# Late gathers two rounds later, and the output stage's own share split between ScalarE and GpSimd, in a five-layer graph network

## The chip, the cores and the metric

The kernel runs on one core of a Trainium2 chip, as one program. Its time is device microseconds from launch to end; the times of the kernel before are 4453.21, 4457.11 and 4452.41 us, so the median is 4453.21 us. Smaller is better. The engines are TensorE (PE, its weight loads PEld), VectorE (DVE), ScalarE (ACT), GpSimd (POOL) and SyncE (SP, which only issues DMAs here). Matrix products go into PSUM; everything else lives in SBUF and in DRAM.

## The reference

A graph with 10000 nodes of 512 features and 20000 edges (5000 random edges, both ways, and a loop at each node), sorted by target. Four blocks follow one another, each on `h = relu(layernorm(x))`, and each adds its result to `x`:

```
L0: three times h = h @ Ws_self[l] + mean_of_neighbours(h) @ Ws_neigh[l] + bs[l], relu between
L1: neigh = mean_of_neighbours(logmap0(h) @ W.T + b);  x += tanh(n) * neigh / n,  n = max(|neigh|, eps)
L2: x += h @ wc + mean over an edge list by source of (h @ wn) + bias
L3: x_l = h @ W_l;  x_r = h @ W_r
    alpha = sum over a head of att * leaky_relu(x_l[src] + x_r[dst]);  softmax over the edges of a target
    x += elu(sum over edges of w * x_l[src] + bias) + h
```

There are eight heads of 64 features in L3. For each target node the softmax contains its own loop, with the node's own `x_l` row and own score.

## The kernel before, in words

Nodes are padded to 10240 and cut into 80 tiles of 128 rows (`N_TILES`), edges into 160 chunks of 128 (`N_CHUNKS`). A sum over neighbours goes in up to 239 steps, one for each pair of an edge chunk and a node tile that meet. A step gathers 128 rows from DRAM by an indirect DMA that GpSimd issues (`gather`, L1249), makes a selection matrix with two ScalarE operations (L1276, L1283), multiplies it with the rows on TensorE (`sum_up`, L1267 and L1268) and adds the PSUM result to the tile on VectorE (L1305).

*How work is ordered.* Each engine has its own program. `staggered(n, steps, early)` writes it: in round i it writes, for each pair (lag, step), the step of index i - lag. So a negative lag is ahead of the round, and the pairs' order in the list is the order inside a round. The engines meet by semaphores; an instruction that waits holds all that stands behind it on its engine.

*The layer with late steps* (mode "exp": it ends L1 and begins L2). The sum before it does the first 160 steps; the other 79 (`LATE`) are done in this layer, beside its dense part. Their rows land in four slots of `w_own`, which is not needed as a weight then (`late_rows`). In round i

- GpSimd issues the gather of step i+6 (it waits for `summed`, until TensorE has done step i+2 and so freed the slot), and then, in rounds that are a multiple of four, the norm's root and a clip (L1133, L1138) and the power -1/2 of the variances (L1126), and copies a bias row into the tile (L1175);
- TensorE turns tile i-15 (L793), multiplies tile i-16 by the weights in twelve products (L609), and does sum step i+2;
- ScalarE takes the high half of the turned tile (L897), makes the hidden rows (L866), takes the high half of the product (L906), squares a finished sum (L844), and makes the selection for later steps (L1276, L1283);
- VectorE scales and adds the kept input (L973), takes the low half of the product (L1041), row statistics (L981, L985, L989 in every fourth round), the low half of the turned tile (L1037), and adds the sum of step i+1 (L1305). In every fourth round it begins with L996, which reads what L1126 wrote.

*The output stage* (`attention_output`, the last 260 us) takes for each tile of nodes the sums over its edges, which earlier stages left in DRAM (`sums_in`, gathered by GpSimd, twelve slots), and adds the node's own loop. Per tile: two coefficients a head from VectorE (made for four tiles at once, L1971 to L1985); `far`, the edges' sum times its coefficient, on VectorE (L1992); `near`, the node's own `x_l` row times its coefficient, on ScalarE, one operation for each of the eight heads with a scalar per row (L1945); then TensorE adds the bias in three products (L1926) and `far` and `near` by products with the identity (L1927, L1928); ScalarE makes -min(x, 0) and its exponential (L1953, L1960); VectorE adds the kept input and ends the tile (L2001, L2008). SyncE loads `left_in` and `rest_in`, six slots each, and stores the result. The lags are: gathers 0, own share 6, far 6, products 7, L1953 8, L1960 9, L2001 10, L2008 and the store 10 to 11. Nothing but the gathers is on GpSimd.

Of the kernel before, what the change touches and what calls it, by code (L numbers as in the profile page):

```python
# [84 lines left out]
def staggered(n, steps, early=0):  # L85


    for i in range(-early, n + max(0, max(lag for lag, _ in steps))):
        for lag, step in steps:
            if 0 <= i - lag < n:  # L90
                step(i - lag)
# [30 lines left out]
def gnn_program(nc, x, src_list, dst_list, Ws_self, Ws_neigh, bs, W1_turned, b1, wc, wn, b2, W_l, W_r, att, b3,  # L122
# [20 lines left out]
    with ctx:  # L143
# [964 lines left out]
        def dense_pool(pool, st, prev):  # L1108
# [68 lines left out]
            if mode == "first":  # L1177
                staggered(N_TILES, [(S + 1, spread)])
            elif mode == "relu":
                if st is stages[SOURCE_PUT]:  # L1180
                    staggered(N_TILES, [(0, put_pairs)])
                if st is stages[SOURCE_STEPS]:
                    tables(0)
            elif mode in ("log", "attn"):
                staggered(N_TILES, [(S + 1, spread)] + ([(H + 2, norm)] if mode == "log" else []) + [(Y, add_rest)]
                          + ([(H, add_rows), (O + 1, weigh)] if mode == "attn" else []))
            else:
                def gather_late(j):
                    if j == 0:
                        pool.wait_ge(*st.at("own_product"))  # L1190
                    if j < LATE:
                        gather(pool, st, j)
                staggered(N_TILES, [(-EARLY, gather_late), (1, norm), (S + 1, spread), (T, clear)], EARLY)

        def Signal_at(st, name, n):
            s = Signal(sem[name])
# [186 lines left out]
        def again(name):  # L1383
# [14 lines left out]
                                    "flow_in", "found", "found_out", "key_made", "keys_row", "leaky", "maxed",  # L1398
                                    "norm", "out_hi", "out_lo", "out_sum", "p_step", "product", "score_out",
                                    "score_turned", "scored", "selected", "squares", "summed", "summed_up",  # L1400
                                    "sums_out", "t_step", "turned", "turned_out", "v_step", "w_hi", "weighed")}
        bias_out = sb("bias_out", [P, D], f32)
        flow = sb("flow", [HALF, 2, N_CHUNKS], f32)
        join = sb("join", [HALF, 2], i32)
# [428 lines left out]
        def attention_output():  # L1833
# [4 lines left out]
            with ExitStack() as local:  # L1838
# [44 lines left out]
                @block.sync  # L1883
                def _(sp):
                    def load_left(t):
                        if t >= LEFT:
                            sp.wait_ge(*done("p_step", t - LEFT + 1))
                        sp.dma_start(left[:, t % LEFT], XL[t * P:(t + 1) * P, :]).then_inc(left_in[t % LEFT].handle, 16)

                    def load_rest(t):  # L1890
                        if t >= REST:
                            sp.wait_ge(*done("out_sum", t - REST + 1))
                        sp.dma_start(rest[:, t % REST], XH[t * P:(t + 1) * P, :]).then_inc(rest_in[t % REST].handle, 16)

                    def stores(t):
                        sp.wait_ge(*done("out_lo", t + 1))
                        sp.dma_start(out[t * P:(t + 1) * P, :], res[:, t % UNROLL]).then_inc(store[t % UNROLL].handle, 16)
                    staggered(N_TILES, [(0, load_left), (3, load_rest), (10, stores)])
                    for s in range(UNROLL):
                        sp.wait_ge(store[s].handle, store[s].after(16 * N_TILES // UNROLL))  # L1900

                @block.gpsimd
                def _(pool):
                    def gathers(t):
                        if t >= ROWS:
                            pool.wait_ge(*done("combined", t - ROWS + 1))
                        if t >= len(got):
                            pool.wait_ge(*landed(got, t - len(got)))
                        pool.indirect_dma_start(out=sums[:, t % ROWS], out_offset=None, in_=AGG_A,  # L1909
                                                in_offset=bass.IndirectOffsetOnAxis(ap=last_d[:, t:t + 1], axis=0),  # L1910
                                                bounds_check=E_PAD, oob_is_err=False).then_inc(got[t % len(got)].handle, 16)

                    staggered(N_TILES, [(0, gathers)])

                @block.tensor
                def _(pe):
                    def mix(t):
                        pe.wait_ge(*done("combined", t + 1))
                        pe.wait_ge(*done("p_step", t + 1))
                        if t >= UNROLL:  # L1920
                            pe.wait_ge(*done("out_lo", t - UNROLL + 1))
                        bank = banks[t % UNROLL][:]
# [10 lines left out]
                def _(act):  # L1933
# [4 lines left out]
                    def own_share(t):  # L1938
                        act.wait_ge(*landed(left_in, t))
                        act.wait_ge(*done("norm", t // UNROLL + 1))  # L1940
                        if t >= UNROLL:
                            act.wait_ge(*done("product", t - UNROLL + 1))  # L1942
                        for h in range(HEADS):
                            one = slice(h * HEAD_DIM, (h + 1) * HEAD_DIM)
                            last = act.activation(near[:, t % UNROLL, one], left[:, t % LEFT, one], ACT.Copy,  # L1945
                                                  scale=coef[:, t // UNROLL % 3, 1, t % UNROLL, h:h + 1])
# [17 lines left out]
                def _(dve):  # L1964
# [11 lines left out]
                    def coefficients(q):  # L1976
                        dve.wait_ge(*done("a_step", q + 1))
                        if q >= 3:
                            dve.wait_ge(*done("p_step", (q - 2) * UNROLL))
                        e, d_ = dif[:, q % 2], den[:, q % 2]  # L1980
                        chain(dve, dve.tensor_tensor(d_, e[:, 0], four(q, D), ALU.mult), v)
                        chain(dve, dve.tensor_tensor(d_, d_, e[:, 1], ALU.add), v)  # L1982
# [79 lines left out]
```

## Time and profile before

| what | value |
|---|---|
| median of three runs | 4453.21 us |
| the profiled execution, whole | 4453.22 us |
| its span, first to last instruction | 4451.1 us |
| TensorE, VectorE, ScalarE, GpSimd busy | 3973.3, 2937.0, 2390.9, 2482.9 us |
| mean granted clock of TensorE | 0.925 |
| L1249 in the layer with late steps | 79 gathers |
| L1945 (own share by head) | 640 operations, 168.2 us busy, 434 ns each |
| L1909 (gather of the output stage) | 80, mean 1080 ns over 72 of them |

Busy time is a sum over the whole program, in which stages with different limits follow each other; what a change in one stage is worth has to be read in that stage. ScalarE's operations overlap: an operation of 434 ns starts less than 434 ns after the one ahead of it, so a rate is read from starts, not from durations. The span is 2.1 us shorter than the execution that it belongs to.

### The profile page before, as it was taken

Reading aid. Unit: us, or ns where it says so; the run is one execution under the profiler, and the core shown is the slowest. Engines: PE = TensorE matmul, PEld = TensorE weight load, DVE = VectorE, ACT = ScalarE, POOL = GpSimd, SP = SyncE. Lnnn points to the kernel's source line nnn. Section 1 sums busy time; section 2 is a strip of 40 time slices with the busy share of each in tenths; the row PEclk is TensorE's granted clock in tenths of the full one; section 3 lists DMA queues with packets and bytes.
Section 4 is the critical chain, followed back from the end, with each engine's and each line's share of the span. In section 5 each row is a group of like instructions: output and inputs, shape, how many; then the busy total and the mean of one; then the engine's idle time right before and its main releaser. Section 6 shows DMA issues by size and latency. Waiting matters only on the chain. (4 is left out here: it accounts for less than half of the span.)

```text
span 4451.1 us, 65045 instructions
## 1 busy us (share of the span) xinstructions
PE 3973.3 (89%) x18443; PEld 1934.2 (43%) x18443; DVE 2937.0 (66%) x4935; ACT 2390.9 (54%) x5748; POOL 2482.9 (56%) x2401
## 2 busy tenths in 40 slices
PE   4699999999999999989967687899899979998698
PEld 3244444554445544434411233444354538666332
DVE  8565677446775457767655777677677756777577
ACT  0155566555663346657755666566434433555499
POOL 0000677765770047755477545477688867777232
PEclk6599999999999999999955799999999986999799
DMA  0398666766667776679854778766655547888598
GB/s 5 117 318 297 213 203 199 173 175 198 204 200 236 262 225 203 197 232 308 264 147 135 225 255 260 231 205 195 184 189 186 188 156 214 269 273 266 204 359 308
DMA packets 492101, 965.59 MB, mean 217 GB/s; under 512 B 98638, under 2 KB 101070, under 8 KB 491747
## 3 DMA queue, kind: packets, MB, share of 16 engines
q1 hardware_dynamic: 358772, 645.06, 43.8%
q0 software_dynamic: 132976, 316.38, 25.2%
q8 instruction: 154, 2.52, 0.2%
q14 instruction: 199, 1.63, 0.1%
HBM read 706.13 MB, written 358.38 MB: 239 GB/s over the span
## 5 line engine op out<-in xcount | busy, mean ns | idle before, releaser
L609 PE MATMUL psum<-w_out,ring 128*128 128x512 f16 x5760 | 1345.5, 384 | 106.5 <-DVE ring L1037 103.3
L1249 POOL DMA_INDIRECT ring<-Z,index_d x799 | 799.6, 1001 | 592.7 <-DMA Z<-ring 317.3
L609 PE MATMUL psum<-w_own,room 128*128 128x512 f16 x3840 | 995.7, 381 | 22.4 <-DMA room<-HT 21.0
L1305 DVE SCALAR_TENSOR_TENSOR acc<-psum,inverse_d,acc 128x512 f32 x956 | 716.1, 749 | 323.6 <-PE psum L1268 186.6
L609 PEld LDWEIGHTS psum<-w_out,ring 128*128 128x128 f16 x5760 | 553.7, 99 | 731.1 <-DVE ring L1037 138.6
L1283 ACT ACTIVATE sel_ring<-square,ones 128x128 f16<-128x128 f16 x1195 | 478.2, 400 | 544.7 <-PE psum L1268 542.9
L897 ACT ACTIVATE ring<-psum 128x512 f16<-128x512 f32 x480 | 286.3, 597 | 865.5 <-PE psum L793 833.7
L609 PEld LDWEIGHTS psum<-w_own,room 128*128 128x128 f16 x3840 | 374.2, 98 | 492.5 <-DMA room<-HT 45.8
L1267 PE MATMUL psum<-ring,sel_ring 128*128 128x512 f16 x1038 | 409.4, 394 | 74.1 <-issue 37.0
L1268 PE MATMUL psum<-ring,sel_ring 128*128 128x512 f16 x1038 | 411.9, 397 | 0.0
L1276 ACT ACTIVATE square<-lane_row,minus_d 128x128 f16<-128x128 f32 x956 | 382.1, 400 | 32.7 <-PE psum L1268 5.1
L1126 POOL TENSOR_TENSOR small<-small,neg_half 128x4 f32<-128x4 f32 x80 | 83.1, 1038 | 437.7 <-DVE small L989 434.5
L1041 DVE SCALAR_TENSOR_TENSOR ring<-psum,ring 128x512 f16<-128x512 f32 x320 | 219.0, 684 | 161.2 <-ACT ring L906 160.9
L1118 POOL TENSOR_TENSOR acc<-acc,room 128x512 f32<-128x512 f32 x160 | 225.7, 1411 | 123.9 <-DMA room<-in_x 98.7
L1034 DVE SCALAR_TENSOR_TENSOR ring<-psum,ring 128x512 f16<-128x512 f32 x160 | 110.4, 691 | 270.7 <-ACT ring L897 269.0
L1249 POOL DMA_INDIRECT ring<-Z_LAST,index_s x239 | 238.8, 999 | 85.8 <-issue 55.8
L866 ACT ACTIVATE room<-acc,small 128x512 f32<-128x512 f32 x320 | 257.0, 804 | 35.7 <-DVE small L996 33.9
L647 DVE SCALAR_TENSOR_TENSOR acc<-psum,acc 128x512 f32<-128x512 f32 x320 | 221.3, 692 | 80.9 <-PE psum L609 48.0
L793 PE MATMUL psum<-ident,room 128*128 128x128 f32 x1280 | 196.2, 277 | 50.7 <-ACT room L866 50.7
L1305 DVE SCALAR_TENSOR_TENSOR acc<-psum,inverse_s,acc 128x512 f32 x239 | 179.5, 751 | 72.0 <-DVE acc L1305 29.1
L1267 PEld LDWEIGHTS psum<-ring,sel_ring 128*128 128x128 f16 x1038 | 101.8, 98 | 286.0 <-ACT sel_ring L1283 124.9
L981 DVE BATCH_NORM_STATS2 six<-acc 128x6 f32<-128x512 f32 x320 | 217.9, 681 | 4.1 <-POOL acc L1118 4.1
(272 smaller groups left out, 6225.1 us busy)
## 6 DMA issues: line engine op xcount, KB each, us to landing
HT<-ring SPq DMA_DIRECT2D x320, 256.0 KB, 3.9
Z<-ring SPq DMA_DIRECT2D x320, 256.0 KB, 4.0
room<-HT SPq DMA_DIRECT2D x320, 256.0 KB
AGG_A<-sums SPq DMA_DIRECT2D x160, 264.0 KB, 4.1
acc<-in_L_gnn_bs SPq DMA_DIRECT2D x160, 256.0 KB, 4.6
X<-acc SPq DMA_DIRECT2D x160, 256.0 KB, 4.3
room<-X SPq DMA_DIRECT2D x160, 256.0 KB, 3.3
acc<-in_x SPq DMA_DIRECT2D x80, 256.0 KB, 5.5
```

The source lines that it names most:

```text
L609: ins = nc.tensor.matmul(bank_[:], left[:, a, k, :], w[:, b, k, :], start=(k, a, b) == PARTS[0], stop=(k, a, b) == PARTS[-1])
L647: dve.scalar_tensor_tensor(tile(t), banks[6 + t % 2][:], 1.0 / W_SCALE, tile(t), ALU.mult, ALU.add)\
L866: act.activation(h_row(mode, t), tile(t), ACT.Relu, bias=col(LNB, t), scale=col(RSTD, t))\
L897: act.activation(hT[t % nh][:, 0].rearrange("p k n -> p (k n)"), banks[t % 2][:], ACT.Relu if mode == "relu" else ACT.Copy).then_inc(sem[" ...
L1041: dve.scalar_tensor_tensor(zout[t % 3][:, 1], banks[2 + t % (6 if mode == "log" else 2)][:], col(FAC, t) if mode == "log" else 1.0 / W_SCA ...
L1118: pool.tensor_tensor(out=tile(t), in0=tile(t), in1=rest[:, t % 2], op=ALU.add).then_inc(sem["combined"], 1)
L1249: pool.indirect_dma_start(out=step_rows(st, i), out_offset=None, in_=Z_LAST if st.order is order_s else Z, in_offset=bass.IndirectOffsetOn ...
L1267: nc.tensor.matmul(banks[bank + i % 4][:], SEL[:, i % 4], its[:, 0:D], start=True, stop=False)
L1268: nc.tensor.matmul(banks[bank + i % 4][:], SEL[:, i % 4], its[:, D:2 * D], start=False, stop=True)\
L1276: act.activation(square[:, i % 2], lane_row[:], ACT.Square, bias=st.order["minus"][:, step:step + 1])\
L1283: act.activation(SEL[:, i % 4], square[:, i % 2], ACT.Relu, bias=ones[:, 0:1], scale=-1.0)\
L1305: dve.scalar_tensor_tensor(its, banks[bank + i % 4][:], st.order["inverse"][:, bass.ds(t, 1)], its, ALU.mult, ALU.add).then_inc(sem["added ...
```

## The change

Two edits that have nothing to do with each other.

First, in the layer with late steps, GpSimd issues in round i the gather of step i+4 and no longer that of step i+6. `EARLY` (6 rounds of lead-in) and every other engine's lags stay.

Second, in the output stage ScalarE makes `near` for the first four heads alone (four operations a tile). GpSimd makes it for the other four in one 128x256 product with the coefficient broadcast over a head's 64 features, ten rounds behind its gather of the same index. A semaphore `w_lo` counts GpSimd's products. TensorE's mix, SyncE's load into the slot of `left_in`, and VectorE's overwriting of the coefficients now wait for it as well as for ScalarE's `p_step`.

```diff
@@ dense_pool, mode "exp" @@
-                staggered(N_TILES, [(-EARLY, gather_late), (1, norm), (S + 1, spread), (T, clear)], EARLY)
+                staggered(N_TILES, [(-4, gather_late), (1, norm), (S + 1, spread), (T, clear)], EARLY)
@@ attention_output, SyncE @@
                         if t >= LEFT:
                             sp.wait_ge(*done("p_step", t - LEFT + 1))
+                            sp.wait_ge(*done("w_lo", t - LEFT + 1))
@@ attention_output, GpSimd @@
-                    staggered(N_TILES, [(0, gathers)])
+                    def own_share(t):
+                        pool.wait_ge(*landed(left_in, t))
+                        pool.wait_ge(*done("norm", t // UNROLL + 1))
+                        if t >= UNROLL:
+                            pool.wait_ge(*done("product", t - UNROLL + 1))
+                        others = slice(HEADS // 2, HEADS)
+                        pool.tensor_tensor(out=by_head(near[:, t % UNROLL])[:, others], in0=by_head(left[:, t % LEFT])[:, others],
+                                           in1=coef[:, t // UNROLL % 3, 1, t % UNROLL, others].unsqueeze(2)
+                                           .to_broadcast([P, HEADS // 2, HEAD_DIM]), op=ALU.mult)\
+                            .then_inc(sig["w_lo"].handle, 1)
+                    staggered(N_TILES, [(0, gathers), (10, own_share)])
@@ attention_output, TensorE @@
                         pe.wait_ge(*done("p_step", t + 1))
+                        pe.wait_ge(*done("w_lo", t + 1))
@@ attention_output, ScalarE @@
-                        for h in range(HEADS):
+                        for h in range(HEADS // 2):
@@ attention_output, VectorE, coefficients @@
                             dve.wait_ge(*done("p_step", (q - 2) * UNROLL))
+                            dve.wait_ge(*done("w_lo", (q - 2) * UNROLL))
```

On GpSimd, at the start of the layer with late steps, the order before is this. `w_own<-Z,index_d` is a late gather.

```order
L1249 DMA w_own<-Z,index_d 128x1024 x11
L1133 TENSOR_TENSOR small<-small,half 128x4
L1138 TENSOR_SCALAR small<-small 128x4
L1249 DMA w_own<-Z,index_d 128x1024 x4
L1133 TENSOR_TENSOR small<-small,half 128x4
```

And after the change:

```order
L1249 DMA w_own<-Z,index_d 128x1024 x9
L1133 TENSOR_TENSOR small<-small,half 128x4
L1138 TENSOR_SCALAR small<-small 128x4
L1249 DMA w_own<-Z,index_d 128x1024 x4
L1133 TENSOR_TENSOR small<-small,half 128x4
```

Nine gathers and no longer eleven stand ahead of the first root. From there to the end of the late steps the two orders read alike, but each gather is that of a step two lower.

At the end of the late steps, again on GpSimd, the order before:

```order
L1249 DMA w_own<-Z,index_d 128x1024
L1133 TENSOR_TENSOR small<-small,half 128x4
L1138 TENSOR_SCALAR small<-small 128x4
L1126 TENSOR_TENSOR small<-small,neg_half 128x4
L1175 COPY acc<-room 128x512 x4
L1133 TENSOR_TENSOR small<-small,half 128x4
```

And after:

```order
L1249 DMA w_own<-Z,index_d 128x1024
L1133 TENSOR_TENSOR small<-small,half 128x4
L1138 TENSOR_SCALAR small<-small 128x4
L1126 TENSOR_TENSOR small<-small,neg_half 128x4
L1175 COPY acc<-room 128x512
L1249 DMA w_own<-Z,index_d 128x1024
L1175 COPY acc<-room 128x512
L1249 DMA w_own<-Z,index_d 128x1024
L1175 COPY acc<-room 128x512 x2
L1133 TENSOR_TENSOR small<-small,half 128x4
```

The last two gathers now stand behind the last group's small operations and among its copies.

On ScalarE, in the middle of the output stage, five operations in a row before:

```order
L1960 ACTIVATE ex<-neg 128x512
L1953 ACTIVATE neg<-psum 128x512
L1945 ACTIVATE near<-left_in,coef 128x64 x8
L1960 ACTIVATE ex<-neg 128x512
L1953 ACTIVATE neg<-psum 128x512
```

After, where the same lines have the numbers L1973, L1966 and L1958:

```order
L1973 ACTIVATE ex<-neg 128x512
L1966 ACTIVATE neg<-psum 128x512
L1958 ACTIVATE near<-left_in,coef 128x64 x4
L1973 ACTIVATE ex<-neg 128x512
L1966 ACTIVATE neg<-psum 128x512
```

Eight operations by head have become four; nothing else moved there. GpSimd, whose program in this stage was one row of 80 gathers, has this after the change, at the start of the stage:

```order
L1911 DMA sums_in<-AGG_A,last_d 128x528 x11
L1921 TENSOR_TENSOR near<-left_in,coef 128x256
L1911 DMA sums_in<-AGG_A,last_d 128x528
L1921 TENSOR_TENSOR near<-left_in,coef 128x256
L1911 DMA sums_in<-AGG_A,last_d 128x528
```

From the eleventh gather on a product follows each gather.

## Rows read from the trace of the kernel before

**Rows 1.** Stretches: us busy of PE, PEld, DVE, ACT, POOL; clock, DMA share, GB/s.

```profile
2493.00:2771.00 278.00, 222.23 (x1044) 107.50 (x1043) 206.11 (x419) 175.87 (x421) 139.67 (x162) 0.94 0.77 254
2771.00:2812.00 41.00, 36.87 (x188) 18.56 (x186) 34.51 (x76) 24.58 (x49) 13.86 (x18) 1.00 0.88 295
```

**Rows 2.** Waits from 2460 to 2840: waiting, releaser, us, times, longest.

```profile
POOL w_own L1249 <- PE psum L1268: 132.6, 45, 7.7
...
DVE small L996 <- POOL small L1126: 42.6, 16, 4.4
...
ACT ring L897 <- DMA HT<-ring: 31.6, 13, 5.0
```

**Rows 3.** Timeline, 2541 to 2562: start, us, engine, line, [idle before <-releaser].

```profile
2546.04 0.17 DVE L989 TENSOR_SCALAR small<-mv 128x4 f32<-128x4 f32 x1
...
2553.40 0.56 DVE L996 SCALAR_TENSOR_TENSOR small<-mv,small 128x4 f32<-128x4 f32 x1 [3.23 <-POOL small L1126]
...
2549.94 1.02 POOL L1249 DMA_INDIRECT w_own<-Z,index_d  x1 [1.82 <-PE psum L1268]
...
2552.34 1.02 POOL L1126 TENSOR_TENSOR small<-small,neg_half 128x4 f32<-128x4 f32 x1
...
2541.14 0.38 PE L1268 MATMUL psum<-w_own,sel_ring 128*128 128x512 f16 x1
...
2548.79 0.38 PE L1268 MATMUL psum<-w_own,sel_ring 128*128 128x512 f16 x1
2549.01 0.60 PE L793 MATMUL psum<-ident,room 128*128 128x128 f32 x4
...
2552.32 0.38 PE L1268 MATMUL psum<-w_own,sel_ring 128*128 128x512 f16 x1
...
2556.47 4.45 PE L609 MATMUL psum<-w_out,ring 128*128 128x512 f16 x12 [3.33 <-DVE ring L1037]
...
2560.97 0.38 PE L1268 MATMUL psum<-w_own,sel_ring 128*128 128x512 f16 x1
```

**Rows 4.** L1268, 2492.8 to 2779.3: ns min/median/max, first and last start.

```profile
L1268 PE MATMUL psum<-w_own,sel_ring x61: 379/379/514, 2492.8 to 2778.6; 128*128 128x512 f16 x61
```

**Rows 5.** Stretches of the output stage and its start, columns as in rows 1.

```profile
4199.00:4205.00 6.00, 0.00 (x0) 0.00 (x0) 0.24 (x2) 0.00 (x0) 4.78 (x5) 0.50 1.04 400
4219.00:4404.00 185.00, 173.21 (x449) 56.87 (x448) 142.47 (x309) 184.69 (x645) 67.75 (x62) 1.00 0.99 353
4404.00:4445.00 41.00, 37.87 (x99) 12.47 (x98) 30.47 (x63) 40.94 (x140) 0.99 (x1) 1.00 0.75 246
```

**Rows 6.** Timeline of ScalarE, 4302 to 4308.

```profile
4302.20 2.07 ACT L1945 ACTIVATE near<-left_in,coef 128x64 f32<-128x64 f32 x8
4304.11 0.68 ACT L1960 ACTIVATE ex<-neg 128x512 f32<-128x512 f32 x1
...
4305.10 2.08 ACT L1945 ACTIVATE near<-left_in,coef 128x64 f32<-128x64 f32 x8
```

**Rows 7.** Timeline of TensorE, 4219 to 4230.

```profile
4221.86 0.82 PE L1926 MATMUL psum<-bias_parts,ones 1*128 1x512 bf16 x3
...
4224.53 0.82 PE L1926 MATMUL psum<-bias_parts,ones 1*128 1x512 bf16 x3
```

**Rows 8.** Timeline of GpSimd and VectorE, 2786 to 2796.

```profile
2790.52 1.48 POOL L1126 TENSOR_TENSOR small<-small,neg_half 128x4 f32<-128x4 f32 x1 [0.28 <-DVE small L989]
...
2793.82 0.13 DVE L996 SCALAR_TENSOR_TENSOR small<-mv,small 128x4 f32<-128x4 f32 x1
```

**Rows 9.** L1037, 2771.5 to 2814.8, columns as in rows 4.

```profile
L1037 DVE TENSOR_TENSOR ring<-psum,ring x13: 668/674/675, 2771.6 to 2814.2; 128x512 f16<-128x512 f32 x13
```

**Rows 10.** L1162, whole program, columns as in rows 4.

```profile
L1162 POOL TENSOR_TENSOR ring<-ring,raw x80: 1262/1714/1721, 3211.2 to 3648.4; 128x512 f32<-128x512 f32 x80
```

**Rows 11.** Groups of VectorE, 3205 to 3645: count | us, mean ns | idle before.

```profile
L1049 DVE TENSOR_TENSOR ring<-ring,room 128x512 f32<-128x512 f32 x79 | 70.1, 887 | 129.5 <-ACT room L917 129.5
```

**Rows 12.** Groups, 4205 to 4451, columns as in rows 11.

```profile
L1992 DVE TENSOR_TENSOR far<-sums_in,coef 128x512 f32<-128x512 f32 x80 | 54.4, 681 | 2.3 <-PE psum L1928 2.3
```

More of the change, by code:

```diff
@@ L1400, in gnn_program @@
                                     "score_turned", "scored", "selected", "squares", "summed", "summed_up",
-                                    "sums_out", "t_step", "turned", "turned_out", "v_step", "w_hi", "weighed")}
+                                    "sums_out", "t_step", "turned", "turned_out", "v_step", "w_hi", "w_lo",
+                                    "weighed")}
         bias_out = sb("bias_out", [P, D], f32)
```

## Prediction, made before the result was known

> **What bounds the kernel now.** I read the page's forty slices first, then the stretches of the two stages that the change touches, then who waits for whom in them, then single instructions. The page alone misleads: averaged over the span TensorE is 89% busy, yet neither changed stage is limited by it.
>
> *The layer that carries the late steps* (about 2443 to 2842 us). In 2493 to 2771, where late sums and the dense layer run together, no engine is full: TensorE 222 of 278 us at a granted clock of 0.94, VectorE 206, ScalarE 176, GpSimd 140, DMA share 0.77; right behind it, 2771 to 2812, without gathers, TensorE has 36.9 of 41 us at full clock [rows 1]. The waits say why. GpSimd stands 132.6 us in front of gathers, until TensorE has freed a slot, and VectorE stands 42.6 us, 16 times, for GpSimd's small power operation (L1126) [rows 2]. One group of four rounds shows the chain [rows 3]. GpSimd's gather starts at 2549.94 after 1.82 us of waiting for L1268; behind it in the same queue stand the small operations of the factor and L1126, which ends at 2553.36. VectorE, idle 3.23 us, starts L996 at 2553.40. What L1126 reads, L989's output, was ready at 2546.21: GpSimd had nothing to wait for there but its gather. TensorE then waits 3.33 us for VectorE's L1037, and its next twelve products take 4.45 us, at the lower clock. So L1268 starts 8.65 us after the one before (2552.32 to 2560.97), where the step before took 3.53 (2548.79 to 2552.32). Over the stretch there are 60 rounds in 2778.6 - 2492.8 = 285.8 us, 4.76 us each [rows 4].
>
> *The output stage* (4193 to 4451 us). ScalarE is busy 184.7 of 185 us, DMA share 0.99 at 353 GB/s [rows 5]. Its tile takes 4305.10 - 4302.20 = 2.90 us, of which the eight multiplications by head take 4304.11 - 4302.20 = 1.91 and the two wide operations 0.99 [rows 6]. Where TensorE sets the pace, early in the stage, a tile takes it 4224.53 - 4221.86 = 2.67 us [rows 7]. VectorE has 142.5 of 185 us, 2.24 a tile [rows 5]. Nobody waits for a landing, although the DMA engines look full.
>
> **Part 1, gathers two rounds later.** No instruction is added or removed. In GpSimd's order each gather stands two rounds further down, so it asks for the slot of a sum that TensorE did two rounds earlier. At the group shown it would ask for L1268 of 2541.14 or so, not of 2548.79; the gather's issue (1.02) is then over before L989 has ended at 2546.21, and the small operations, with L1126 the last (2553.36 - 2550.96 = 2.40 us from the gather's end), are over by about 2548.6 at the latest, before VectorE would come to L996 at 2550.17 (2553.40 less its wait of 3.23) [rows 3]. That this works without the gather in front, the stretch behind shows: L1126 ends at 2792.00, 1.8 us ahead of L996 at 2793.82, which does not wait [rows 8].
>
> What is late next? Without stalls a round without a late step takes (2814.2 - 2771.6) / 12 = 3.55 us [rows 9]. A sum adds two products on TensorE between the twelve and the turn, 0.43 us (L1268's spacing to L793, twice 0.22 [rows 3]). That gives 3.98, and I take it rather than the 3.53 of the good round, since DMA landings of HT are close behind: ScalarE waited 31.6 us, 13 times, for them [rows 2]. DMA goes to 0.77 x 4.76 / 3.98 = 0.92 of its share. The gather itself now leads its use by four rounds, 16 us, and costs 1 us of issue and a landing of some us; the slot was free early. GpSimd's 140 of 278 us leaves room. Gain: 60 x (4.76 - 3.98) = **47 us**. Bounds: all rounds at (2552.32 - 2541.14) / 3 = 3.73, the unstalled ones of that group [rows 3], give 62; if half of it comes back as other waits, 23. The ramp ahead of 2493, where TensorE is at half clock and gathers follow each other closely, may lose up to three GpSimd chains of 2.4, 7 us; I count nothing.
>
> **Part 2, the own share split.** ScalarE drops four of eight multiplications: 1.91 / 2 = 0.96 a tile, so 2.90 becomes 1.95. GpSimd gets one product of 128x256 a tile. Its price is not in the trace: its 128x512 products take 1.26 to 1.72 us [rows 10], half of the width 0.63 to 0.86 with nothing fixed, and at most 1.72; I take 0.8. With a gather's issue (1.02 [rows 3]) and some 0.3 between them GpSimd needs 2.1 us. The product stands behind the gather of ten tiles ahead. It waits for the TensorE product four tiles back, over a round before GpSimd's next gather may start (that waits for VectorE's L1992 of a later tile), so nothing behind it is held. TensorE, SyncE's loads of left and VectorE's coefficients get one more wait each; each is for a tile that GpSimd finishes about two rounds before. At the start eleven gathers of 1.3 stand ahead of the first product, but TensorE needs it only at 4209 and runs at half clock there.
>
> What ends last then? TensorE with 2.67; VectorE with 2.24 plus what GpSimd's reads cost it; DMA. For VectorE the attention layer shows the price: L1049, a product of the same form, takes 887 ns beside GpSimd's arithmetic, where L1992 takes 681 beside none [rows 11, 12]. Two such operations a tile give at most 2.24 + 0.4 = 2.65. For DMA: at 353 GB/s a tile takes 2.90 us, so moves 1.02 MB; the best stretch, reads alone, has 400 GB/s at a share of 1.04 [rows 5]. That would be 2.56 a tile; scaling only the share, 0.99 to 1.04, gives 2.76. I take **2.80** for mixed traffic. Some 61 tiles (4228 to 4404) gain 0.10, and the 12 after the last gather, where DMA falls to 0.75, gain 2.90 - 2.67 = 0.23: 6 + 3 = **9 us**. Bounds: 73 x 0.23 = 17, and a loss of 73 x 0.1 = 7.
>
> The Trainium skill's page "DMA: Bandwidth & Descriptors", section Specifications, gives about 358 GB/s of HBM bandwidth for a core; by it this part would gain only in the last 12 tiles. The trace's 400 GB/s over 6 us speaks against it [rows 5], and that is why "DMA is full already" is a rival and not my forecast.
>
> **Sum.** The profiled execution took 4453.22 us (span 4451.1 and 2.1 around it), the same as the median of 4453.21. 4453.2 - 47 - 9 = **4397 us**.
>
> **Rivals.**
> 1. *DMA is full already*: the output stage stays at 2.90, part 1 works. For it: share 0.99 for 185 us. Against it: no wait for a landing. 4453 - 47 - 3 = 4403.
> 2. *The stall moves*: VectorE no longer waits for L1126, but ScalarE waits for HT's landing or TensorE for a gather that GpSimd issues behind its small operations. For it: the 31.6 us [rows 2], and DMA that would reach 0.92. 4453 - 23 - 6 = 4424.
> 3. *Part 1 does nothing*: L1126 was held by its own inputs. Against it: L989 was over 4 us earlier [rows 3]. 4453 - 9 = 4444.
> 4. *Slower*: GpSimd and VectorE exclude one another in the output stage. If the product takes 1.72 us as at full width, and VectorE stands still for all of it, a tile takes 2.24 + 1.72 = 3.96, and 73 x 1.06 = 77 us are lost: 4453 - 47 + 77 = 4483. It decides from 2.90 + 47 / 73 = 3.54 a tile, so from 1.3 us of standing still. The attention layer, with 1.72 us products beside it, shows 0.2 us each [rows 10 to 12]. The Trainium skill, "SBUF — State Buffer", section "SBUF: two separate sides", says just this: a VectorE operation with two inputs in SBUF and a GpSimd operation lock each other out for the whole instruction. L1049 is stretched, but not by a whole instruction.
>
> **How the numbers follow.** Forecast 0.62, rival 1 0.15, rival 2 0.14, rival 3 0.04, slower 0.05. The likeliest one's own range is 4380 to 4412. For 8 in 10 it has to take in rivals 1 and 2: 4376 (62 and 15 gained) to 4430. A measurement of this kernel tells 0.2%, 9 us, from no change. Faster than that: 0.92; within it, rival 3's upper side and part of 4: 0.03; slower 0.05.
>
> **What would show it.** In the late layer: VectorE's wait for L1126 gone, GpSimd's wait for L1268 shorter, granted clock near 1.00, L1268 about 4.0 apart. In the output stage: ScalarE at some 70%, L1926 about 2.8 apart, L1992 stretched to at most 0.9. I am wrong if L1268 stays over 4.4 apart, or if output tiles take over 2.9.

## The result and the profile after

The changed kernel takes 4392.53 us (median of three runs, 4384.42 to 4398.65). Its ratio to the kernel before is 0.986, with a 95% interval of 0.9833 to 0.9887, so 50 to 74 us were gained. The forecast was 4397 us, in a range of 4376 to 4430. The profiled execution took 4392.53 us itself (span 4390.7), so its trace can be read against the 4451.1 us of before directly: 60.4 us shorter.

Where they went is told by the first gather of each stage:

| from one stage's first gather to the next | before | after | gained |
|---|---|---|---|
| launch to the layer with late steps | 2444.3 | 2442.0 | 2.3 |
| layer with late steps | 405.0 | 359.2 | 45.8 |
| next layer and the attention projections | 805.0 | 806.8 | -1.8 |
| attention over the edges | 539.0 | 544.1 | -5.1 |
| output stage, to the end | 257.8 | 238.6 | 19.2 |

The three stages without an edit are 4.6 us apart together; the two with one gave 65.0 us.

The stretches of after that answer to [rows 1] (first two) and [rows 5] (the others), with the same columns: the stretch, its us, busy us (and count) of TensorE, its weight loads, VectorE, ScalarE and GpSimd, then granted clock, DMA share, GB/s.

```profile
2488.00:2731.00 243.00, 216.09 (x1085) 108.91 (x1084) 207.66 (x434) 179.05 (x432) 136.06 (x162) 0.99 0.90 299
2731.00:2765.00 34.00, 30.67 (x155) 15.13 (x153) 28.10 (x63) 20.13 (x39) 10.40 (x14) 1.00 0.84 291
4158.00:4164.00 6.00, 0.00 (x0) 0.00 (x0) 0.50 (x4) 0.26 (x1) 4.76 (x5) 0.50 1.05 397
4178.00:4346.00 168.00, 168.00 (x443) 55.39 (x441) 149.77 (x313) 132.66 (x396) 121.52 (x127) 1.00 1.03 392
4346.00:4383.00 37.00, 37.00 (x98) 12.31 (x98) 30.53 (x58) 28.08 (x83) 8.91 (x13) 1.00 0.79 268
```

In the late layer TensorE does the same work at a granted clock of 0.99 where it had 0.94, and DMA goes from a share of 0.77 to 0.90. In the output stage TensorE is busy for all 168 us, where ScalarE was the full engine before. DMA moves 392 GB/s for 168 us, where it moved 353 [rows 5].

The waits of after in the late layer, 2440 to 2800, to be held beside [rows 2] (who waits, for whom, us in total, times, longest):

```profile
POOL w_own L1249 <- PE psum L1268: 63.3, 32, 3.6
...
DVE ring L1041 <- ACT ring L906: 42.6, 50, 2.6
ACT ring L897 <- DMA HT<-ring: 35.7, 26, 2.9
PE psum L609 <- DVE ring L1037: 34.3, 47, 1.9
...
DVE acc L1305 <- issue: 14.5, 8, 2.3
```

VectorE's 42.6 us for GpSimd's L1126 have no row any more, and GpSimd's own wait for a slot is halved. The late sums (L1268) now stand 4.04 us apart over the 60 rounds that stood 4.76 apart in [rows 4].

What is left of the irregularity is this, in the timeline of after, 2515 to 2523 (start, us, engine, line, operation, idle before it and its releaser):

```profile
2515.57 2.75 PE L609 MATMUL psum<-w_out,ring 128*128 128x512 f16 x12
...
2515.84 1.04 POOL L1126 TENSOR_TENSOR small<-small,neg_half 128x4 f32<-128x4 f32 x1 [0.24 <-DVE small L989]
...
2517.88 0.75 DVE L1305 SCALAR_TENSOR_TENSOR acc<-psum,inverse_d,acc 128x512 f32 x1 [2.12 <-issue]
...
2521.14 4.45 PE L609 MATMUL psum<-w_out,ring 128*128 128x512 f16 x12 [1.95 <-DVE ring L1037]
...
2521.72 0.15 DVE L996 SCALAR_TENSOR_TENSOR small<-mv,small 128x4 f32<-128x4 f32 x1
```

L1126 is over by 2516.88 and L996 starts at 2521.72 without waiting: the repair works as drawn in the prediction. But VectorE stands 2.12 us ahead of L1305 although nothing that the profile shows holds it ("issue"). In the code that is the place where, before every eighth sum, VectorE loads the eight tile numbers of the next steps into registers. The last row of the waits above has such an idle stretch eight times in the late layer, 14.5 us in total; each is of 1.45 to 2.28 us. TensorE then waits 1.95 us, and its twelve products take 4.45 us instead of 2.75, the slow ones of [rows 3] over again.

The output stage of after by groups, 4150 to 4391 (count, then us in all and mean ns, then idle before). L1911 is the gather, L1921 GpSimd's half of the own share, L2006 what L1992 was before:

```profile
L1911 POOL DMA_INDIRECT sums_in<-AGG_A,last_d x80 | 96.4, 1204 | 19.1 <-issue 13.4 <-POOLq L1722 3.4 <-DVE far L2006 1.4
...
L1921 POOL TENSOR_TENSOR near<-left_in,coef 128x256 f32<-128x256 f32 x80 | 55.8, 697 | 55.5 <-PE psum L1941 44.1 <-DVE coef L1999 11.3
L2006 DVE TENSOR_TENSOR far<-sums_in,coef 128x512 f32<-128x512 f32 x80 | 55.6, 697 | 1.8 <-PE psum L1941 1.7
```

The new product takes 0.70 us, and VectorE's L2006 697 ns where it had 681 [rows 12].

### The profile page after: what moved, and what is told of

The parts are those of the page before. It is cut to its first block and busy times, and to the rows that moved or that the text cites. A ratio compares the mean times of both kernels' runs of the same rounds, so it can differ in the third digit from the quotient of the medians.

```text
span 4390.7 us, 65036 instructions
## 1 busy us (share of the span) xinstructions
PE 3962.2 (90%) x18443; PEld 1935.4 (44%) x18443; DVE 2941.7 (67%) x4935; ACT 2320.9 (53%) x5428; POOL 2545.8 (58%) x2481
## 5 line engine op out<-in xcount | busy, mean ns | idle before, releaser
L1305 DVE SCALAR_TENSOR_TENSOR acc<-psum,inverse_d,acc 128x512 f32 x956 | 716.3, 749 | 328.3 <-PE psum L1268 180.5
L1268 PE MATMUL psum<-ring,sel_ring 128*128 128x512 f16 x1038 | 412.2, 397 | 0.0
L1126 POOL TENSOR_TENSOR small<-small,neg_half 128x4 f32<-128x4 f32 x80 | 83.2, 1040 | 441.5 <-DVE small L989 437.9
L1041 DVE SCALAR_TENSOR_TENSOR ring<-psum,ring 128x512 f16<-128x512 f32 x320 | 219.3, 685 | 159.6 <-ACT ring L906 158.9
L1118 POOL TENSOR_TENSOR acc<-acc,room 128x512 f32<-128x512 f32 x160 | 225.5, 1410 | 123.0 <-DMA room<-in_x 98.2
L1305 DVE SCALAR_TENSOR_TENSOR acc<-psum,inverse_s,acc 128x512 f32 x239 | 179.5, 751 | 72.6 <-PE psum L1268 31.5
```

The source lines that it names most:

```text
L1041: dve.scalar_tensor_tensor(zout[t % 3][:, 1], banks[2 + t % (6 if mode == "log" else 2)][:], col(FAC, t) if mode == "log" else 1.0 / W_SCA ...
L1118: pool.tensor_tensor(out=tile(t), in0=tile(t), in1=rest[:, t % 2], op=ALU.add).then_inc(sem["combined"], 1)
L1268: nc.tensor.matmul(banks[bank + i % 4][:], SEL[:, i % 4], its[:, D:2 * D], start=False, stop=True)\
L1305: dve.scalar_tensor_tensor(its, banks[bank + i % 4][:], st.order["inverse"][:, bass.ds(t, 1)], its, ALU.mult, ALU.add).then_inc(sem["added ...
```

## The experiments

All ratios are to runs of the kernel before on the same chip, with 95% intervals. "After" is the changed kernel. A "tile" is the mean distance of TensorE's first bias product of a tile over tiles 20 to 64; before had 2.95, after has 2.66.

**Part 1 alone, and part 2 alone.** The first is after with the output stage of before, the second is before with the output stage of after.

> Only the first edit, output stage as before. Theory: the two parts are independent and the gathers' later place alone removes VectorE's wait for L1126 in the late layer. Expected 43 us of gain (60 rounds from 4.76 to 4.04 as in the changed kernel's trace): about 4410 us. Rival, that part of this stage's gain comes from run to run differences elsewhere (stages that the change does not touch were 5 us apart between the two traces): 4400 to 4405, or over 4420.

> Only the second edit; the gathers six rounds ahead as before. Theory: the output stage goes from 2.91 to 2.66 us a tile whatever came before it, 18 to 19 us of gain: 4434 us, and the late layer keeps 4.76 us a round. Rival (the late layer's rounds are slow for another reason than the gather's place): 4.0 us a round here too.

Part 1 alone: 4407.12 us, ratio 0.9889 (0.9866 to 0.9912). Rounds of 4.04 us, tiles of 2.95 as before. Part 2 alone: 4441.10 us, ratio 0.9962 (0.9947 to 0.9977). Rounds of 4.78 us, tiles of 2.66. Against the 4455.15 us of before in these runs that is 48 and 14 us; together 62, and both edits gave 61. So they add up. Part 2 alone was forecast at 4434 us and missed that by 7: its output stage is shorter by the 18 us that were forecast (239 us from its first gather to the end, before 258), but its profiled execution came to the late layer 10 us later than before did, in code that is the same. The output stage of part 1 alone, 4205 to 4380:

```profile
4205.00:4380.00 175.00, 161.49 (x418) 53.11 (x417) 136.79 (x299) 175.00 (x611) 56.78 (x52) 1.00 1.00 351
```

ScalarE is full and DMA moves 351 GB/s at a share of 1.00. With the other stage changed alone the wait that part 1 removes is still whole, in the waits of part 2 alone, 2440 to 2860:

```profile
DVE small L996 <- POOL small L1126: 41.7, 16, 3.9
```

**How far to move the gathers.**

```diff
-                staggered(N_TILES, [(-4, gather_late), (1, norm), (S + 1, spread), (T, clear)], EARLY)
+                staggered(N_TILES, [(-3, gather_late), (1, norm), (S + 1, spread), (T, clear)], EARLY)
```

The second kernel has -5 in that place.

> Changed kernel with the gathers three rounds later instead of two (lag -3). If the gather's slack is large, as read (issued four rounds, 16 us, before its use), one round less costs nothing and the time is that of the changed kernel, 4392 within 6 us. If a gather landing is what the remaining stalls of 5.4 us every eight rounds wait for, rounds get longer: over 4400. The theory for those stalls is VectorE's register load ahead of every eighth sum, so no change.

> Changed kernel with the gathers only one round later than before (lag -5). The gather then waits for the sum of TensorE's last round and not of the one before. If the stall goes in proportion, half of the 43 us is left: 4413. If it is a threshold (L1126 must be over before VectorE comes to L996, and one round of 3.7 us is more than the 3.2 us of waiting), nearly all of the gain is there already: 4392 to 4398. I expect the threshold.

Lag -3: 4392.15 us, ratio 0.9847 (0.9823 to 0.9871), rounds of 4.03. Lag -5: 4394.82 us, ratio 0.9865 (0.9838 to 0.9891), rounds of 4.03. In the waits of lag -3 and then of lag -5, 2440 to 2800, GpSimd's wait for a slot:

```profile
POOL w_own L1249 <- PE psum L1268: 5.9, 5, 2.4
```

```profile
POOL w_own L1249 <- PE psum L1268: 84.7, 43, 5.0
```

GpSimd waits 5.9, 63.3 and 84.7 us with lags of -3, -4 and -5, and 132.6 with -6 [rows 2]; the round takes 4.03, 4.04, 4.03 and 4.76. VectorE's wait for L1126 is in none of the three. So the length of GpSimd's wait does not tell the time. What counts is whether L1126 is over before VectorE comes to L996: one round is enough, and the second bought nothing. Both forecasts held.

**The whole own share on GpSimd.** One product of 128x512 a tile, and ScalarE's four operations gone (the line numbers of this kernel are two to four lower: L1919 the product, L2002 the edges' product).

```diff
-                        pool.tensor_tensor(out=by_head(near[:, t % UNROLL])[:, others], in0=by_head(left[:, t % LEFT])[:, others],
+                        pool.tensor_tensor(out=by_head(near[:, t % UNROLL]), in0=by_head(left[:, t % LEFT]),
...
-                    staggered(N_TILES, [(1, in_four(exps)), (6, own_share), (9, powers), (8, negatives)])
+                    staggered(N_TILES, [(1, in_four(exps)), (9, powers), (8, negatives)])
```

> The changed kernel with the whole own share of the output stage on GpSimd, one product of 128x512 a tile, and ScalarE's part gone. Theory (GpSimd shares the SBUF with VectorE for small stretches only, TensorE sets the pace): the product takes twice the 0.60 to 0.70 us of half width, 1.2 to 1.45, with a gather of 1.1 to 1.2 GpSimd needs 2.4 to 2.65 us a tile, VectorE's L2006 stays near 0.75; a tile takes 2.66 to 2.8 us and the run 4390 to 4402. Rival (each excludes the other for whole instructions): VectorE's two-input operations of 0.7 us stand still for 1.3 us each time they meet, VectorE's tile goes from 2.2 past 3.3, and the run takes over 4440.

4437.91 us, ratio 0.9961 (0.9948 to 0.9975), tiles of 3.36 us. My theory said 2.66 to 2.8 and fell; the rival said over 3.3 a tile, and has it. GpSimd and VectorE in the timeline of this kernel, 4257 to 4263:

```profile
4257.23 1.93 DVE L2002 TENSOR_TENSOR far<-sums_in,coef 128x512 f32<-128x512 f32 x1
...
4257.55 1.05 POOL L1919 TENSOR_TENSOR near<-left_in,coef 128x512 f32<-128x512 f32 x1
...
4260.40 2.20 DVE L2002 TENSOR_TENSOR far<-sums_in,coef 128x512 f32<-128x512 f32 x1
...
4260.98 1.06 POOL L1919 TENSOR_TENSOR near<-left_in,coef 128x512 f32<-128x512 f32 x1
```

GpSimd's products end at 4258.60 and 4262.04, and L2002, an operation of 0.68 us, ends at 4259.16 and 4262.60: both times 0.56 us behind GpSimd's end. It stands still for the whole of the product. Not every L2002 meets one: of four in a row two take 1.93 and 2.20 us and two 0.68 to 0.8, and once in four tiles it is a small operation of the coefficients with two inputs (L1981) that takes 1.53 us instead of 0.18. Over tiles this makes 1.07 us of standing still a tile, which is one product of 1.05; with VectorE's 2.24 of the prediction that is 3.3, near the 3.36 measured. By the Trainium skill, "SBUF — State Buffer", section "SBUF: two separate sides", a VectorE operation with two inputs in SBUF and a GpSimd operation that reads SBUF exclude each other for a whole instruction; the trace agrees.

Once seen there, it can be read in the kernel before as well. Its timeline in the attention layer, 3400 to 3406, shows GpSimd and VectorE taking turns:

```profile
3400.93 1.27 POOL L1156 TENSOR_TENSOR acc<-acc,room 128x512 f32<-128x512 f32 x1 [0.31 <-ACT room L866]
...
3401.86 0.89 DVE L1049 TENSOR_TENSOR ring<-ring,room 128x512 f32<-128x512 f32 x1 [1.20 <-ACT room L917]
3402.16 1.72 POOL L1162 TENSOR_TENSOR ring<-ring,raw 128x512 f32<-128x512 f32 x1
...
3403.34 1.09 DVE L1053 SCALAR_TENSOR_TENSOR ring<-ring 128x512 f32<-128x512 f32 x1
3403.84 1.72 POOL L1118 TENSOR_TENSOR acc<-acc,room 128x512 f32<-128x512 f32 x1
3404.35 0.67 DVE L1058 TENSOR_REDUCE own_scores<-ring 128x8 f32<-128x512 f32 x1
3404.94 0.63 DVE L996 SCALAR_TENSOR_TENSOR small<-mv,small 128x4 f32<-128x4 f32 x1
```

L1162 ends at 3403.88, and L1053 at 3404.43, 0.55 behind it. L1118 needs 1.27 us alone and ends at 3405.56, 1.13 behind L1053. L996, a 0.15 us operation, ends at 3405.57, with L1118. Only L1058, which has one input, takes its usual 0.67 in the middle of L1118. The 0.2 us by which L1049 is stretched is not the price of a whole collision but what was left of GpSimd's operation ahead of it: L1156 ends at 3402.20, and L1049 at 3402.75, again 0.55 behind.

**TensorE with less work, and DMA with less work.** The first has one of three bias products in the output stage, so the two low parts of the bias are left out. The second has that too, and loads `rest` for the first six tiles alone (that edit is not shown), so a quarter of a tile's traffic is gone and later tiles add earlier values.

```diff
-                        for k in range(3):
+                        for k in range(1):
```

> The changed kernel with one of the three bias products in the output stage (the two low parts of the bias are left out). TensorE then needs 2.66 - 2 x 0.22 = 2.22 us a tile. Theory A (TensorE alone limits the changed stage, the DMA engines at a share of 1.03 still have room): a tile takes 2.25 to 2.35, VectorE's 2.2 being next, and the run is 80 x 0.35 = 28 us shorter, about 4364. Theory B (the DMA engines are as full as they look; TensorE and DMA end together): a tile stays at 2.6 or more and the run within 5 us of 4390.

> As the one before (one of three bias products), and the rest half of the input is loaded for the first tiles only, so the later tiles add the values of those; this takes one of four transfers of a tile away. Theory B of the run before: the tile now falls to what VectorE or TensorE needs, 2.25 to 2.35, run about 4364. Theory A: the same time as the run before, within 5 us.

Less TensorE: 4387.77 us, ratio 0.9842 (0.9824 to 0.9860), tiles of 2.77 us. Less DMA as well: 4382.80 us, ratio 0.9831 (0.9813 to 0.9849), tiles of 2.77. The stretch from 4210 to 4330 of the first and then of the second, columns as above:

```profile
4210.00:4330.00 120.00, 99.05 (x217) 33.02 (x215) 116.97 (x219) 90.72 (x269) 89.49 (x87) 1.00 1.03 384
```

```profile
4210.00:4330.00 120.00, 98.68 (x217) 33.04 (x216) 117.11 (x215) 91.86 (x275) 90.91 (x88) 1.00 0.92 287
```

Theory A wanted 2.25 to 2.35 a tile, theory B the same once DMA is relieved; neither has it, although theory B's numbers would have fitted the first run alone. The ratios of the two runs overlap with after's, so what these kernels show is their tiles and not their whole time. DMA is not the bound of these two: at 287 GB/s instead of 384 the tile is the same to 0.01 us. TensorE is not either, with 99 of 120 us. VectorE is full, with 117. The timeline of the first, 4252 to 4255:

```profile
4252.47 0.76 DVE L2006 TENSOR_TENSOR far<-sums_in,coef 128x512 f32<-128x512 f32 x1
4252.79 0.91 POOL L1921 TENSOR_TENSOR near<-left_in,coef 128x256 f32<-128x256 f32 x1
4253.15 1.10 DVE L2015 SCALAR_TENSOR_TENSOR low<-ex,rest_in 128x512 f32<-128x512 f32 x1
```

L1921 wants to run at 4252.79, has to wait for L2006 (to about 4253.15), and ends at 4253.70, 0.55 behind it; L2015, queued at 4253.15, ends at 4254.25, again 0.55 behind L1921. So VectorE stands 0.4 us in L2015. That happens in three tiles of four (38 of 51 take 1.10 us); in the fourth the product meets a small operation of the coefficients (L1984), which takes 0.60 us instead of 0.18. In after the same product meets something else, 4236 to 4243:

```profile
4236.43 0.60 POOL L1921 TENSOR_TENSOR near<-left_in,coef 128x256 f32<-128x256 f32 x1 [0.45 <-PE psum L1941]
4236.44 0.69 DVE L2022 SCALAR_TENSOR_TENSOR res<-psum,low 128x512 f32<-128x512 f32 x1
...
4239.09 0.91 POOL L1921 TENSOR_TENSOR near<-left_in,coef 128x256 f32<-128x256 f32 x1 [0.45 <-DVE coef L1999]
...
4241.76 0.60 POOL L1921 TENSOR_TENSOR near<-left_in,coef 128x256 f32<-128x256 f32 x1 [0.57 <-PE psum L1941]
4241.87 0.54 DVE L1985 TENSOR_TENSOR dif<-sums_in,m 128x32 f32<-128x32 f32 x1
```

TensorE's product of a tile (L1941) releases GpSimd's, and in the first of these rows VectorE is then at L2022, which reads PSUM and one tensor in SBUF: 0.60 and 0.69 us, nobody stretched. Of 52 products from 4210 to 4350, 38 take 0.60 to 0.62 us, 25 of them beside L2022; the other 14 begin under an operation of VectorE with two inputs (L2015, once L2006) and take 0.90 to 0.93. The one that VectorE pays, once in four tiles, is the small L1985 with 0.35 us. With TensorE's beat of 2.66 us the two hardly cost each other anything; in the kernel with less TensorE work they collide in every tile, and its tiles are slower, 2.77. That it is the beat that keeps them apart is read from these two kernels; no run shifts the two engines against each other and leaves the rest alone. (From first tile to last it takes 212.5 us where after takes 214.9, for the tiles at both ends, where TensorE alone sets the pace, are quicker.)

**The width of the product.** After with one bias product (the two low parts left out again), two heads on GpSimd (128x128) and six on ScalarE.

```diff
-                        others = slice(HEADS // 2, HEADS)
+                        others = slice(HEADS * 3 // 4, HEADS)
...
-                        for h in range(HEADS // 2):
+                        for h in range(HEADS * 3 // 4):
```

> As the run with one of three bias products (two low parts of the bias left out), but GpSimd multiplies two heads of a tile (128x128) and ScalarE six. Exclusion theory, taken from the two last runs (an operation of VectorE with both inputs in SBUF and a product of GpSimd never run at the same time, each waits for the whole of the other): GpSimd's product takes 1.05 us at 128x512 and 0.60 at 128x256, so 0.37 at 128x128, of which some 0.3 keeps VectorE standing instead of 0.54; a tile falls from 2.76 us to about 2.52 and the run from 4388 to about 4370. ScalarE would need 0.99 + 6 x 0.24 = 2.43. Rival (something else holds VectorE at 2.76, so that the width of GpSimd's product does not matter): tile 2.7 or more, run 4383 or more.

4371.92 us, ratio 0.9830 (0.9808 to 0.9852). Tiles of 2.62 us, between first and last 203.6 us where less TensorE alone had 212.5. The timeline, 4236 to 4238:

```profile
4236.53 0.68 DVE L2006 TENSOR_TENSOR far<-sums_in,coef 128x512 f32<-128x512 f32 x1
4236.93 0.54 POOL L1921 TENSOR_TENSOR near<-left_in,coef 128x128 f32<-128x128 f32 x1
4237.13 0.89 DVE L2015 SCALAR_TENSOR_TENSOR low<-ex,rest_in 128x512 f32<-128x512 f32 x1
```

L2015 takes 0.89 us, 0.21 less than beside the product of double width and 0.20 more than its 0.69 alone. The price of a collision follows the width of GpSimd's product, as the exclusion theory had it. The forecast tile, 2.52, was too short by 0.10. VectorE now waits 6.1 us in 120 for stores (16 times), and ScalarE is busy 114 of 120 us; which of them sets the 2.62 is not shown. The whole time came out as forecast (4370), but by luck: the kernel before took 4448.53 us beside this run and 4456.36 beside less TensorE, and the two ratios overlap. The 9 us are seen in the output stage alone.

**The register load.** In the late layer the load is issued a few operations earlier, ahead of VectorE's wait in L1041. The load itself, taken out of `add` into `add.fetch`, is the same (not shown).

```diff
-                steps = [(S + 2, shift), (3, exp_factor), (Y, move_on), (O, out_low), (S, statistics), (T, low),
-                         (S, aggregate), (Y + 2, weights), (-1, add_step(dve, st, 4))]
+                add = add_step(dve, st, 4)
+                steps = [(S + 2, shift), (3, exp_factor), (Y, move_on), (-1, add.fetch), (O, out_low), (S, statistics),
+                         (T, low), (S, aggregate), (Y + 2, weights), (-1, add)]
```

> The changed kernel with VectorE's register load of the next eight steps' tiles moved, in the late layer, from just before every eighth sum to before its wait on the TensorE product, that is some operations earlier. The changed kernel has stalls of about 2 us there, one in eight rounds: VectorE idle 2.12 us ahead of L1305, TensorE 1.95 us for L1037 behind it, and twelve products at the lower clock. Theory (the load's latency is the stall, and an earlier place overlaps it with a wait VectorE has anyway): 8 x (5.4 - 4.0) = 11 us fewer in the late layer, run 4380 to 4388. Rival (the load blocks the queue wherever it stands): 4390 to 4395, no change.

> The kernel with the register load moved ahead alone, again, beside the changed kernel on the same chip: late layer 7 us shorter, run 4383 to 4389 where the changed kernel has 4390 to 4395. Rival: no difference beyond the spread of runs.

> The changed kernel once more, word for word, as the measure for the two kernels that are compared with it: 4390 to 4395. Its untouched attention stages took 544 us between their first gather and the output stage's first gather, where four other kernels with the same code took 537 to 540 and three 545 to 546; if that is chance of the run and nothing of the kernel, it may come out at either.

> The changed kernel with the register load moved ahead and the gathers three rounds ahead instead of four. Both edits only take waits away, so their gains of 0.11 and 0.02 us a round add up at best: late layer 8 us shorter than the changed kernel's, run 4382 to 4388, or 0.998 to 0.999 of it. If the gathers' landing becomes late at three rounds when the stalls are gone, 4390 or more.

| kernel | us (range) | ratio, 95% | late round | late layer |
|---|---|---|---|---|
| after, again | 4386.57 (4380.73 to 4391.97) | 0.9860 (0.9842 to 0.9877) | 4.02 | 358.2 |
| load early | 4386.94 (4384.25 to 4396.00) | 0.9842 (0.9827 to 0.9857) | 3.93 | 353.6 |
| load early, again | 4379.08 (4375.51 to 4384.61) | 0.9850 (0.9835 to 0.9865) | 3.91 | 351.0 |
| load early, lag -3 | 4372.20 (4367.12 to 4377.33) | 0.9835 (0.9822 to 0.9849) | 3.92 | 351.7 |

In the late layer the early load gives 5 to 8 us, in three traces of three: 351.0 to 353.6 us, where the nine other traces with lags of -3 to -5 have 356.1 to 360.3. The idle stretches ahead of the sum that the profile puts down to "issue", eight in after, are gone in all three, so the load is what made them. But 11 us were forecast; what keeps the rest is not shown. The whole time shows the gain less clearly: the two runs with lag -4 overlap with after, and those of 4379.08 and 4372.20 us lie below their forecasts of 4383 to 4389 and 4382 to 4388. The last one does not overlap with it (4377.33 against 4380.73) and is the fastest full kernel here, but only 6.5 us of its 23.3 us lead between the profiled executions (4388.6 and 4365.3 of span) lie in the edited layer. The rest lies in stages whose code is the same; from the first gather of the attention over the edges to that of the output stage it took 530.9 us, and after, again 539.2. That stage took between 530.9 and 546.3 us in the fourteen traces of this case, 544.1 in after itself and 539.2 in the same kernel again, so it varies from run to run by more than the 5.1 us of the first table, which are then no sign of an effect of the change.

## Why the prediction was right, point by point

**Part 1, mechanism.** Right in each link that it named: L996's wait gone, the wait for L1268 shorter (132.6 to 63.3 us), granted clock 0.99, landings of HT a little more in the way (31.6 to 35.7 us, no new bound). Part 2 alone left the 41.7 us standing, part 1 alone took them. Rivals 2 and 3 fell: the stall did not move, and L1126 was held by the gather.

**Part 1, size.** 60 rounds x (4.76 - 4.04) = 43 us, forecast 47. The value of 3.98 for a round was right for a wrong reason. Undisturbed rounds go in pairs of 3.46 and 3.97, mean 3.72, which is the 3.73 that I had as the upper bound and set aside in favour of a sum from the stage behind. More than half of what brings the mean to 4.04 is in the rounds of the register load, one in eight: six of 5.4 to 5.5 us and one of 7.3. The prediction did not know it, though the kernel before has the same idle stretches ahead of L1305, 0.7 to 2.1 us, among its longer rounds. The early load brought the mean to 3.92; what holds the remaining 0.2 us above 3.72 is open. The ramp, for which up to 7 us of loss stood open, lost nothing: from the layer's first gather to the first of the 60 rounds 48.5 us before and 46.0 after.

**Part 2, size.** Forecast 9 us, measured 18.8 between the first tile and the last (233.6 to 214.9), 17 being my upper bound. So the gain lies outside my own bounds for this part, and that the total was near is luck. The term that was mis-sized is the tile: 2.80 was taken, for DMA in mixed traffic, and it is 2.66, TensorE's own pace [rows 7]. I had scaled a share of 0.99 up to 1.04, but a share near 1 does not tell that the engines can move no more: it went from 0.99 to 1.03 while the rate rose from 353 to 392 GB/s, and of the two kernels with less TensorE work the one with a quarter less traffic had no shorter tile. The Trainium skill, "DMA: Bandwidth & Descriptors", gives in its Specifications 358 GB/s for a core, and rival 1 would have fitted it. The 392 GB/s measured decide against it for this core, which ran alone; further down, in its section "Bandwidth", the same page gives about that figure for each core when both of a pair stream, which was not the case here. The gain exceeds even 73 x 0.23 because the tile of before was longer than I read it: [rows 6] show one of 2.90, but the mean over tiles 20 to 64 is 2.95, since ScalarE has another operation once in four tiles. ScalarE was busy 132.7 of 168 us after the change, 79% and not the 70% named: that is 2.10 us a tile where 1.95 was forecast.

**GpSimd's product.** Forecast 0.8 us from half of the 128x512 products, measured 0.60 alone and 0.70 in the mean. The rows that I halved held stretched instances: 1.26 is that product alone, 1.71 with a collision [rows 10]. They also were of another form: with the broadcast coefficient 128x512 takes 1.05.

**The slower rival.** This is where the reasoning was wrong although the outcome was right, and here too it was luck. I took 0.2 us for the price of a collision and wrote that L1049 is stretched, but not by a whole instruction. The exclusion is for a whole instruction; a mean of 887 ns beside 681 [rows 11, 12] hides it, and the timeline next to it would have shown it. The change was spared for two reasons: the product is short, 0.60 us, which the prediction had counted on (with 0.8), and half of the products fall beside VectorE's one wide operation that reads PSUM, which it had not seen. In the kernel with less TensorE work it cost VectorE 0.4 us in every tile, and even there a tile took 2.77, less than the 2.95 of before. With the product at full width the rival's mechanism is there: 3.36 a tile instead of 2.66, 45 us lost against after in the ratio (0.9961 to 0.9860). The rival had 3.96 with a product of 1.72; it was to decide from 3.54.

**The sum.** 43 + 19 and 3 more of the late layer's ramp make 65; other stages took 5 back, which is within what they differ by from run to run. 47 + 9 = 56 was near by luck: the two terms were off in opposite directions, by -4 and +10.

## What to carry to other kernels

Ask of an in-order queue not how long an instruction waits but what stands behind it and when that is needed: a wait of 63 us cost nothing where one of 133 us cost 43. Before a second engine is given SBUF work beside VectorE, look in the timeline at single pairs, not at means: does a stretched instruction end a fixed time behind the other engine's? If so, the price is what is left of the other instruction, up to the whole of it; here it fell with the width of the product, and it was not paid where VectorE's operation read PSUM. A DMA share of 1.0 with nobody waiting for a landing was no proof of a full DMA: the rate still rose from 353 to 392 GB/s.

## What the runs showed of the hardware

- GpSimd's product in SBUF with a broadcast coefficient took 0.60 us at 128x256 and 1.05 at 128x512, and 0.39 at 128x128, when nothing met it.
- It and a wide VectorE operation with both inputs in SBUF (L2006, L2015) did not run at the same time in any pair of the twelve traces that have such a product: where their rows overlap by more than 0.15 us, one of the two is stretched by as much. L2022, with one input in PSUM, took at most 0.70 us in all 53 cases from 4210 to 4350 of after, and L1058, with a single input, its usual 0.67 beside L1118.
- At the load of eight registers VectorE stood still for 1.45 to 2.28 us, eight times in the late layer of after, with no releaser in the profile; behind one of them TensorE, idle for 1.95 us, had its next twelve products in 4.45 us instead of 2.75.
- One core alone moved 392 GB/s for 168 us after the change, and 402 GB/s in 120 us of the kernel with two heads.
